# Front of a quantized transformer kernel: weight loads, tile updates and first products reordered

**Profiler page.** How to read it: one execution, slowest core, us unless ns; L and a number is a source line. 1 busy time by engine, 2 the same in 40 slices (tenths; PEclk the granted TensorE clock), 3 DMA queues, 4 the chain that set the end, 5 groups by cost and what they waited for, 6 DMA issues and landing times. The chain is left out here.

```text
span 1585.1 us, 28443 instructions
## 1 busy us (share of the span) xinstructions
PE 1496.3 (94%) x11348; PEld 758.7 (48%) x11348; DVE 1063.8 (67%) x1945; ACT 904.2 (57%) x1646; POOL 475.1 (30%) x360
## 2 busy tenths in 40 slices
PE   3599998987999999999999999999999999999799
PEld 1256665443444445454545454444444444455444
DVE  6688997666756766776777677766766666655522
ACT  5567774334876665657475657565656665443312
POOL 1188881001543332322232223222322322011000
PEclk9899998998999999999999999999999999999899
DMA  9644543842323333433343334334332345501032
GB/s 338 230 137 147 149 146 120 290 132 74 100 87 94 94 74 94 100 94 74 91 104 83 75 85 108 86 76 92 96 93 73 74 94 132 187 2 42 21 100 86
DMA packets 210652, 173.22 MB, mean 109 GB/s; under 512 B 145543, under 2 KB 154152, under 8 KB 208344
## 3 DMA queue, kind: packets, MB, share of 16 engines
q1 hardware_dynamic: 209224, 171.32, 39.0%
q10 hardware_dynamic: 1296, 0.09, 0.1%
HBM read 128.08 MB, written 9.73 MB: 87 GB/s over the span
## 5 line engine op out<-in xcount | busy, mean ns | idle before, releaser
L593 PE MATMUL bank<-area 128*128 128x512 f16 (+2 forms) x1664 | 483.1, 317 | 0.0
L592 PE MATMUL bank<-area 128*128 128x512 f16 (+2 forms) x1664 | 480.7, 318 | 1.5 <-DVE area L1209 0.8
L594 PE MATMUL bank<-area 128*128 128x512 f16 (+2 forms) x1664 | 481.5, 317 | 0.0
L2117 POOL TENSOR_TENSOR area<-area 128x512 f16<-128x512 f32 x128 | 148.9, 1163 | 297.0 <-ACT area L1859 297.0
L592 PEld LDWEIGHTS bank<-area 128*128 128x128 f16 (+1 forms) x1664 | 154.2, 97 | 145.9 <-issue 15.3
L594 PEld LDWEIGHTS bank<-area 128*128 128x128 f16 (+1 forms) x1664 | 154.3, 97 | 120.8
L593 PEld LDWEIGHTS bank<-area 128*128 128x128 f16 (+1 forms) x1664 | 154.4, 98 | 113.5
L1866 ACT ACTIVATE area<-bank 128x512 f16<-128x512 f32 x128 | 76.6, 598 | 220.9 <-PE bank L594 218.7
L1398 DVE SCALAR_TENSOR_TENSOR area<-bank,area 128x512 f16<-128x512 f32 x128 | 88.5, 691 | 153.0 <-ACT area L1860 153.0
L1401 DVE SCALAR_TENSOR_TENSOR area<-bank,area 128x512 f16<-128x512 f32 x128 | 88.1, 688 | 92.3 <-ACT area L1866 92.3
L1858 ACT ACTIVATE area<-bank 128x512 f16<-128x512 f32 x128 | 79.9, 624 | 91.6 <-PE bank L594 91.6
(11 more groups left out here) (228 smaller groups left out, 2782.8 us busy)
## 6 DMA issues: line engine op xcount, KB each, us to landing
area<-in_ctx SPq DMA_DIRECT2D x16, 1024.0 KB, 11.6
xn<-in_ctxT SPq DMA_DIRECT2D x16, 1024.0 KB, 4.9
area<-in_g_q SPq DMA_DIRECT2D x33, 256.0 KB, 2.9
g_pairs<-area SPq DMA_DIRECT2D x33, 256.0 KB, 2.1
Qh<-g_pairs SPq DMA_DIRECT2D x33, 256.0 KB, 2.7
area<-in_qw_q SPq DMA_DIRECT2D x32, 256.0 KB, 2.9
area<-in_scales_q SPq DMA_DIRECT2D x32, 256.0 KB, 3.7
area<-in_qw_o SPq DMA_DIRECT2D x32, 256.0 KB, 3.7
```

The costliest lines, as they stand in the source:

```text
L592: nc.tensor.matmul(ps, lh, rh, start=first, stop=False)
L593: nc.tensor.matmul(ps, lh, rl, start=False, stop=False)
L594: return nc.tensor.matmul(ps, ll, rh, start=False, stop=last)
L2117: pool.tensor_tensor(ksql[:, j, :], ksq[j % 2], ksqh[:, j, :], ALU.subtract).then_inc(s["q_sql"], 1)
```

**Old kernel.**

| | us |
|---|---|
| median of three runs | 1589.55 |
| lowest and highest | 1587.58, 1590.46 |
| the profiled execution: its own time | 1586.91 |
| its span in the profile | 1585.1 |
| TensorE (PE) matmul busy | 1496.3 (94%) |
| VectorE (DVE) busy | 1063.8 (67%) |
| ScalarE (ACT) busy | 904.2 (57%) |
| GpSimd (POOL) busy | 475.1 (30%) |

**Reference program.**

```python
def _L0_xattn_ref(x1, x2, x1_scale, x1_zp, x2_scale, x2_zp):
    def fake_quant(x, scale, zp):
        q = jnp.clip(jnp.round(x / scale + zp), 0, 255)
        return (q - zp) * scale
    return jnp.matmul(fake_quant(x1, ...), fake_quant(x2, ...))

def _L0_attn_ref(h, scales_q, ..., qw_q, ...):          # 32 query heads, 8 KV heads, 128 wide
    q = h @ ((qw_q.astype(float32) - 8) * jnp.repeat(scales_q, 128, axis=0))   # k, v alike
    ...                                                  # rope, causal softmax, values
    return ctx @ dequant(qw_o, scales_o)

x = x + _L0_xattn_ref(_layernorm(x), ctx_4096, ...)      # ctx_4096: 16 x 512 x 512
x = x + _L0_attn_ref(_layernorm(x), ...)
x = x + _L0_ffn_ref(...); x = x + _L1_xattn_ref(...); x = x + _L1_attn_ref(...); x = x + _L1_ffn_ref(...)
```

**Modification.** Of the six weight loads of group 0, the first two now follow the context blocks 11 and 13, and the other four follow the last context block; before, all six stood between context blocks, after blocks 4, 6, 8, 10, 12 and 14. The updates of tiles 0, 1 and 2 move from behind blocks 4, 8 and 12 to behind blocks 6, 10 and 14, and each tile's `norm_out` to one block later. TensorE transposes tiles 0, 1 and 2 after blocks 8, 12 and 15, into banks 6 and 7, and their splits move with them. The products of units 0, 1 and 2 are begun on the 384 tokens of the first three tiles, before tile 3 is ready, and finished on its 128 tokens afterwards. The scaling and splitting of the weights is put in an order to suit, on ScalarE, VectorE and GpSimd.

```diff
--- before.py
+++ after.py
@@ -51,6 +51,10 @@
 NCU = 8
 NCQ = 4
 FIRST = 4
+BLOCK_AT = (11, 13)
+UPDATE_AT = (6, 10, 14)
+TURN_AT = (8, 12, 15)
+SPLIT_AT = (12, 15)
 NR = 6
 NA = 10
 EARLY = 6
@@ -372,8 +376,10 @@
                 if b >= NC:
                     sp.wait_ge(s["ctx_scaled"], b - NC + 1)
                 sp.dma_start(cf[b % NC], A["ctx_4096"][b].rearrange("(c p) d -> p c d", p=P)).then_inc(ctx_loaded[b % NC], 16)
-                if B - 2 * NU <= b and (b - B) % 2 == 0:
-                    load_block((b - B + 2 * NU) // 2, 0, True)
+                if b in BLOCK_AT:
+                    load_block(BLOCK_AT.index(b), 0, True)
+            for u in range(len(BLOCK_AT), NU):
+                load_block(u, 0, True)
             for g in range(1, NKV):
                 for u in range(NU):
                     load_block(u, g, False)
@@ -565,6 +571,9 @@
 
 
 
+        def turned_bank(r, t):
+            return (6 if r == 1 else 0) + t % 2
+
         def transpose_tile(pe, r, ready, base, step, t):
             pe.wait_ge(s[ready], base + (t + 1) * step)
             if t >= 2:
@@ -573,7 +582,7 @@
                 else:
                     pe.wait_ge(s["xt_high"], t - 1)
             for c in range(KC):
-                mm = nc.tensor.transpose(bank[t % 2][:, c * P:(c + 1) * P], xn[:, t, c * P:(c + 1) * P], ident[:])
+                mm = nc.tensor.transpose(bank[turned_bank(r, t)][:, c * P:(c + 1) * P], xn[:, t, c * P:(c + 1) * P], ident[:])
             mm.then_inc(s["transposed"], 1)
 
         def transposes(pe, r, ready, base, step=1):
@@ -608,13 +617,18 @@
                     nc.tensor.matmul(pa[S * i:S * i + S, :], xTh[:, c, b * S:(b + 1) * S], cq[b % NCQ][:, c, :], start=(c == 0), stop=(c == CC - 1))
                     mm = nc.tensor.matmul(pb[S * i:S * i + S, :], ones16[:, 0:S], cq[b % NCQ][:, c, :], start=(c == 0), stop=(c == CC - 1))
                 mm.then_inc(s["ctx_used"], 1)
-
-            transposes(pe, 1, "ln_out", TT)
-            pe.wait_ge(s["xt_low"], TT)
+                if b in TURN_AT:
+                    transpose_tile(pe, 1, "ln_out", TT, 1, TURN_AT.index(b))
 
 
             def after(g, n):
                 return not isinstance(g, int) or g >= n
+
+            def early_unit(u, cols):
+                ps = bank[unit_b[u]]
+                for c in range(KC):
+                    mm = split3(ps[:, cols], wh[u][:, c, :], wl[u][:, c, :], xTh[:, c, cols], xTl[:, c, cols], c == 0, c == KC - 1)
+                return mm
 
             def unit(u, g):
                 n = g * NU + u
@@ -670,8 +684,8 @@
                 mm.then_inc(s["pv_done"], 1)
 
 
-            def group(g):
-                for u in range(NU):
+            def group(g, first=0):
+                for u in range(first, NU):
                     if u == 1 and after(g, 2):
                         values(g - 2)
                     if u == 2 and after(g, 1):
@@ -680,7 +694,18 @@
                         turn(g - 1)
                     unit(u, g)
 
-            group(0)
+            three, rest = slice(0, N - P), slice(N - P, N)
+            pe.wait_ge(s["xt_low"], TT - 1)
+            for u in range(3):
+                pe.wait_ge(s["w_low"], u + 1)
+                if u == 2:
+                    transpose_tile(pe, 1, "ln_out", TT, 1, TT - 1)
+                    pe.wait_ge(s["x_ready"], TT - 1)
+                early_unit(u, three)
+            pe.wait_ge(s["xt_low"], TT)
+            for u in range(3):
+                early_unit(u, rest).then_inc(s["unit_done"], 1)
+            group(0, 3)
             group(1)
             for g in range(2, NKV):
                 group(g)
@@ -1101,7 +1126,7 @@
         def split_low_tile(ve, r, t):
             ve.wait_ge(s["xt_high"], TT * r + t + 1)
             tok = slice(t * P, (t + 1) * P)
-            ve.tensor_tensor(xTl[:, :, tok], bview(t % 2, KC, P), xTh[:, :, tok], ALU.subtract).then_inc(s["xt_low"], 1)
+            ve.tensor_tensor(xTl[:, :, tok], bview(turned_bank(r, t), KC, P), xTh[:, :, tok], ALU.subtract).then_inc(s["xt_low"], 1)
 
         def split_low(ve, r):
             for t in range(TT):
@@ -1153,22 +1178,26 @@
                 ve.wait_ge(s["l0x_step"], 2 * t + 2)
                 ve.scalar_tensor_tensor(out=x[:, t, :], in0=acc, scalar=s12[:, 0:1], in1=x[:, t, :], op0=ALU.mult, op1=ALU.add).then_inc(s["x_ready"], 1)
                 norm_stats(ve, 1, t)
-                if t >= 1:
-                    norm_out(ve, 1, t - 1)
 
             for b in range(B):
                 ve.wait_ge(s["ctx_scaled"], b + 1)
                 if b >= NCQ:
                     ve.wait_ge(s["ctx_used"], b - NCQ + 1)
                 ve.tensor_scalar(cq[b % NCQ], cu[b % NCU], MID, 1.0, ALU.subtract, ALU.mult).then_inc(s["ctx_coded"], 1)
-                if b >= B - LEAD:
-                    weight(b - B + LEAD, 0)
-                if b % PB == 0 and b:
-                    tile_update(b // PB - 1)
+                if b - 2 in BLOCK_AT:
+                    weight(BLOCK_AT.index(b - 2), 0)
+                if b in UPDATE_AT:
+                    tile_update(UPDATE_AT.index(b))
+                if b - 1 in UPDATE_AT:
+                    norm_out(ve, 1, UPDATE_AT.index(b - 1))
+                if b in SPLIT_AT:
+                    split_low_tile(ve, 1, SPLIT_AT.index(b))
+            weight(2, 0)
+            split_low_tile(ve, 1, TT - 2)
             tile_update(TT - 1)
             norm_out(ve, 1, TT - 1)
             ve.wait_ge(s["const_loaded"], 80)
-            split_low(ve, 1)
+            split_low_tile(ve, 1, TT - 1)
 
             def tb(v):
                 return v[:].rearrange("p (o s) -> p o s", o=1).to_broadcast([P, B, S])
@@ -1649,10 +1678,13 @@
                 ve.tensor_tensor(x[:, t, :], x[:, t, :], gout[t], ALU.add).then_inc(s["x_ready"], 1)
 
 
+        def split_high_tile(act, r, t):
+            act.wait_ge(s["transposed"], TT * r + t + 1)
+            nc.scalar.activation(xTh[:, :, t * P:(t + 1) * P], bview(turned_bank(r, t), KC, P), ACT.Copy).then_inc(s["xt_high"], 1)
+
         def split_high(act, r):
             for t in range(TT):
-                act.wait_ge(s["transposed"], TT * r + t + 1)
-                nc.scalar.activation(xTh[:, :, t * P:(t + 1) * P], bview(t % 2, KC, P), ACT.Copy).then_inc(s["xt_high"], 1)
+                split_high_tile(act, r, t)
 
         @block.scalar
         def _(act):
@@ -1687,11 +1719,19 @@
                 nc.scalar.activation(cu[b % NCU], cf[b % NC], ACT.Identity, bias=sc[:, 3:4], scale=rc[:, 1:2]).then_inc(s["ctx_scaled"], 1)
                 if b == FIRST - 1:
                     split_high(act, 0)
-                if b >= B - LEAD - 1:
-                    weight_scale(b - B + LEAD + 1, 0)
-            for u in range(LEAD - 1):
-                weight_high(u, 0)
-            split_high(act, 1)
+                if b - 2 in BLOCK_AT:
+                    weight_scale(BLOCK_AT.index(b - 2), 0)
+                if b - 3 in BLOCK_AT:
+                    weight_high(BLOCK_AT.index(b - 3), 0)
+                if b in SPLIT_AT:
+                    split_high_tile(act, 1, SPLIT_AT.index(b))
+            weight_high(1, 0)
+            weight_scale(2, 0)
+            split_high_tile(act, 1, TT - 2)
+            weight_high(2, 0)
+            weight_scale(3, 0)
+            split_high_tile(act, 1, TT - 1)
+            weight_high(3, 0)
 
             def rotate(u, g):
                 act.wait_ge(s["unit_done"], g * NU + u + 1)
@@ -1735,7 +1775,8 @@
                     if u == 5 and after(g, 1):
                         turn_high(g - 1)
                     if u + LEAD - 1 < NU:
-                        weight_high(u + LEAD - 1, g)
+                        if g > 0 or u > 1:
+                            weight_high(u + LEAD - 1, g)
                     elif not last:
                         weight_high(u + LEAD - 1 - NU, g + 1)
                     if u + LEAD + 1 < NU:
@@ -2057,6 +2098,7 @@
 
             for u in range(LEAD - 1):
                 w_low(u, 0)
+            w_low(2, 0)
             ln_root(pool, 1, range(TT - 1, TT))
 
             def rope_sum(u, g):
@@ -2075,7 +2117,8 @@
             def group(g, last):
                 for u in range(NU):
                     if u + LEAD - 1 < NU:
-                        w_low(u + LEAD - 1, g)
+                        if g > 0 or u > 0:
+                            w_low(u + LEAD - 1, g)
                     elif not last:
                         w_low(u + LEAD - 1 - NU, g + 1)
                     if u >= 1:
```

**Effect.** The edit hardly moved the run time (-0.23%).

| | before | after |
|---|---|---|
| median of 20 runs each, same chip | 1589.07 us | 1586.43 us |
| mean of the same runs | 1589.41 us | 1586.24 us |
| lowest, highest | 1587.20, 1592.51 | 1582.25, 1590.27 |
| the profiled execution: time, span | 1586.91, 1585.1 us | 1588.76, 1586.9 us |

The ratio after to before is 0.9977, with a 95% interval of 0.9970 to 0.9984: faster by a quarter of a per cent. The two profiled executions stand the other way round, one 2.2 us under its kernel's median and one 2.3 us over it. Their spans say nothing of the change; their stretches do.

The account below looks back on a forecast made before the run. The front was taken as bound by full DMA engines, then TensorE's wait for tile 3. Earlier landing 5.5 us plus 3 us made 8.5, less about 1 to GpSimd, about 7.5: 1582 us, likely 1577 to 1588.

Parts of the forecast that it names:

- The loads bound the front, and moving four of them behind the context gives 5.5 us: Front, DMA full from 20 to 60 us: 2.1 MB moved at 381 GB/s, last context block landing near 56, not 61.4.
- The third product ends 8.5 us earlier: TensorE in the front: third product done near L+21 instead of L+24 (L the landing), 3 us more, 8.5 in all.
- Two reasons given on the way: Front, TensorE: units 0 and 1 on three tiles run partly at low clock; short matmuls of the rests hide weight loads poorly.
- Only about 1 us of this is lost to GpSimd: GpSimd, without a pause from 83.8 us, starts its rope sums earlier by about as much; only about 1 us lost.
- From there TensorE is nearly always busy and passes the gain on: Behind the front: TensorE is nearly always busy, so about 7.5 us reach the end.
- The feared case: Weight block 2 lands 10 us late, holding tile 3's update and GpSimd's chain: gain gone, about 1594 us; slower had 0.06.

**Why the prediction was right or wrong.**

**Main cause.** The change is faster because it brings the first score products of attention group 0 forward by 5.9 us in one trace and 7.1 in another. It is only 3.2 us faster by the means of 20 runs each (forecast: 7.5), because TensorE gives much of that lead back later: 1.7 us to a low-clock stretch near 98 us, whose cause is open, and 2.7 to 2.9 us between 1303 and 1442 us, which come with the 36 extra matmuls of the change itself. "Lead" is here how much earlier one and the same instruction of ScalarE starts than in a trace of the kernel before.

Both parts of the change carry the early scores. With the weight loads put back between the context blocks the scores start 4.0 us later than in the second trace of the changed kernel (98.4 for 94.3 us), and the mean time of ten runs is 3.0 us higher. With the first three products not begun early they start 4.2 us later (98.5 for 94.3), but the mean is only 1.9 us higher, which is within the scatter of ten runs. The parts overlap, as 4.0 and 4.2 add up to more than 7.1.

**The loads bound the front, and moving four of them behind the context gives 5.5 us.** Right for the landing: ScalarE took the last context block at 56.3 us instead of 61.4. Part of it is lost on the way to tile 3, whose update was forecast to start about 8 us behind the landing and started 10.5 us behind it in one trace and 9.1 in the other (66.8 and 65.5 us; 66.8 before). VectorE has the update of tile 2 ahead of the last block's recoding, so that this gains 3.4 us (60.2 for 63.6), and has weight block 2 and a low split ahead of tile 3's update. In the first trace the products of the last block also ran at the low clock (0.63 us each instead of 0.38).

**The third product ends 8.5 us earlier.** About right: it ended near 76.1 us instead of 85.4, so 9.3 us earlier. Two reasons given on the way did not hold. The products on three tiles ran at the full clock (granted 1.00 from 66.6 to 75.8 us), not partly at the low one. And the short matmuls of 128 columns started 0.055 us apart, a third of the 0.163 us of those of 384 columns, so they lost nothing to their weight loads.

**Only about 1 us of this is lost to GpSimd.** Wrong in size and in place. GpSimd's first rope sum follows the first product and not the third. The first product is now finished on its last 128 tokens only behind the first part of the third, at about 74.8 us instead of 80.3, so 5.5 us earlier. ScalarE, which has weight splits ahead of it, reads it at 75.4 (80.3 before), and the rope sum starts 5.8 us earlier (78.0 for 83.8). From there the scores follow 17.6 to 18.1 us later in every kernel measured, so next to nothing is lost behind it. With two low splits moved from GpSimd to VectorE the lead at 94 us grew by 1.4 us and the time not at all (1585.5 for 1585.4 us). The lead at the scores is 2.6 us below the 8.5 in one trace and 1.4 in the other, where 1 us was forecast.

**From there TensorE is nearly always busy and passes the gain on.** This is the step that failed. It holds from 387 to 1303 us, where no trace moves against another by over 0.1 us. It fails at two places in both traces of the changed kernel and in neither of the kernel before, and at a third in one trace of the two:

- Near 98 us the granted clock falls to 0.5 for 3.4 us, and 1.7 us are lost. Filling TensorE's waits ahead of it with spare matmuls (busy 16.9 of 18 us instead of 12.2) did not take it away. It showed in five of the six traces with the longer TensorE program, among them one with the three products whole and 36 spare matmuls (from 101.6 us), and in none of the three with the old length. Its cause stays open.
- Between 1303 and 1442 us both traces lose 2.7 to 2.9 us. Of this 1.0 us is lost where TensorE waits for VectorE near 1325 us, for 1.5 us instead of 0.45. The rest is lost behind a pause of TensorE of 2.2 us near 1397 us, put down to issue, with 3.4 us of low clock behind it; the kernel before has its pause of 2.3 us near 1425 us, and the clock doesn't follow. The kernel with whole products has neither loss. With 36 spare matmuls added to it, its trace has both, the pause moves from 1424 to 1400 us, and its mean rises from 2.5 to 0.1 us under the kernel before. So these losses come with the length of TensorE's program and not with the early start. (The intervals of the two times, 0.9975 to 1.0001 and 0.9986 to 1.0011, overlap; the moved pause does not depend on them.) How much is lost varies: 2.6 to 5.5 us in the six traces with the longer program, the 5.5 in two that have 10.2 us of low clock there.
- Between 200 and 387 us one trace of the changed kernel loses 3.2 us and the other 0.2, by 41 and 34.1 us of low clock. One program does both, so this goes with the single execution, as does the range of 8 us between the changed kernel's fastest and slowest run; whether the change makes the worse case more frequent is not shown.

The second trace can be summed up: 7.1 us in the front, less 1.7 at 98 us, less 0.2 to 387 us, less 2.7 from 1303 to 1442 us, leaves 2.5 us at 1442, and 2.3 us come back behind it, so that this execution ended 4.7 us ahead of the first trace of the kernel before; the first trace of the changed kernel ended 1.8 us behind it. No pair of traces stands for the means, which differ by 3.2 us. The feared case, weight block 2 so late that it holds up tile 3 by 10 us, did not happen: VectorE took it at 63.8 us.

The Trainium skill, "Runtime: NRT & Kernel Launch", section "Instruction fetch mechanics", says that an engine streams its instructions in 16 KiB blocks by a DMA queue of its own and that the cost of a block's boundary is mostly hidden. The profile agrees on the size: the queue of kind instruction moved 1.47 MB in 90 packets, 16.3 KB each, for 89 packets before. The traces also show the two together. In the changed kernel a packet of that queue starts at 1396.0 us and the pause begins at 1396.2; in the kernel before a packet starts at 1423.0 and the pause begins at 1423.3. Of the 13 pauses of over 1 us put down to issue in nine traces, 12 begin 0.2 to 0.9 us behind the start of such a packet. But most packets bring no pause: in the kernel before 17 of them start between 1290 and 1490 us, and two pauses stand there. What makes one of them hold TensorE up is not shown.

The Trainium skill, "TensorE: Matmul & The Clock Gate", section "The HAM clock gate (the "warmup" mystery)", says that the same kernel spends a different number of matmuls at the low clock at its start from run to run. The traces show the like further in: 6.8 us of low clock from 57.8 and 3.4 us from 57.0 in two executions of one program.

**What to carry to other kernels.**

A lead won early is not yet a gain at the end: follow it through the trace by the start of one and the same instruction before and after. Where products are cut in two to fill a wait, count the extra instructions too: here 36 matmuls on top of 11,348 moved a pause of 2 us to where the low clock followed it, 1300 us behind the edit. Ask which product the next engine waits for first: cutting all three in two made the first one late. For differences of a few microseconds take two traces of each kernel before a loss is explained.

**What the runs showed of the hardware.**

TensorE pauses of 2.0 to 2.3 us that wait for nothing in the profile stood ahead of the same matmul in every trace of a program length: the 9,973rd in three traces, and the 9,592nd in six traces of programs 36 or 58 matmuls longer, some 25 us earlier. In two executions of one program they agreed within 0.1 us in length. The kernel with 58 more matmuls had a further pause of 3.45 us at 1459 us, where the kernels of the old length had one of 1.5 to 1.8 us near 1477.

The low clock near 98 us came upon a TensorE that had been busy for 16.9 of the 18 us from 76 to 94.

Matmuls of 128 columns, each with its own weight load, started 0.055 us apart at the full clock, those of 384 columns 0.163 us.
